# Narrow attention: filling the stacks from SBUF directly instead of through a DRAM scratch

### What is the reference?

```python
x = x + _L0_attn_a_ref(_layernorm(x), ...)   # stage L0a, hyperbolic, not touched
x = x + _L0_ffn_ref(_layernorm(x), ...)      # stages F, MOE
x = x + _L0_attn_b_ref(_layernorm(x), ...)   # stage L0b
x = x + _L0_ffn_ref(_layernorm(x), ...)      # stages F, MOE
x = x + _L1_attn_a_ref(_layernorm(x), ...)   # stage L1a, heads of 64, not touched
x = x + _L1_ffn_ref(_layernorm(x), ...)      # stage Q
x = x + _L1_attn_b_ref(_layernorm(x), ...)   # stage L1b
x = x + _L1_ffn_ref(_layernorm(x), ...)      # stage Q

# the attention of L0b; F and L1b have the same core
q, k, v = jnp.split(jnp.einsum('btd,ed->bte', x, Wqkv), 3, axis=-1)     # 16 heads of 8
scores = jnp.einsum('bhqd,bhkd->bhqk', q, k) / sqrt(8)
weights = softmax(where(causal, scores, -inf), axis=-1)
y = jnp.einsum('bhqk,bhkd->bhqd', weights, v)
return jnp.einsum('btd,ed->bte', y.reshape(B, T, 128), Wout)
```

### What was edited?

The scratch, its two writes and the semaphore `parts_out` go away in the narrow attention. Each of the 24 DMAs of a stack now reads 64 partitions of `parts` (512 bytes in each) and writes the same 8 partitions of the stack (4 KB in each); the order of the elements is the same. Whoever waited for `parts_out` before overwriting a buffer of `parts` (ScalarE, GpSimd) now waits until the stack of two sequences ago has landed.

```diff
-        parts_out, st_in = sem("parts_out"), [sem(f"stacks_in{i}") for i in range(NSTACK)]
+        st_in = [sem(f"stacks_in{i}") for i in range(NSTACK)]
...
+        def parts_free(eng, j):
+
+            if j >= 2:
+                eng.wait_ge(st_in[(j - 2) % NSTACK], 16 * NIN * ((j - 2) // NSTACK + 1))
+
...
                     sp.wait_ge(parts_ready, j + 1)
                     if j >= 2:
                         sp.wait_ge(st_in[(j - 2) % NSTACK], 16 * NIN * ((j - 2) // NSTACK + 1))
-                    for half in range(2):
-                        sp.dma_start(scr[par, half].rearrange("a p t -> p a t"),
-                                     parts[:, par, :, half * T:(half + 1) * T]).then_inc(parts_out, 16)
                     sp.wait_ge(e_ready, UN * (j - NSTACK + 1))
-                    sp.wait_ge(parts_out, 32 * (j + 1))
                     for i in range(NBLK):
                         for hh in range(2):
                             at = HALF * hh + 8 * i
                             for dst, part, half in ((qst, QPART[i], 0), (kst, KPART[i], 1)):
-                                src = scr[par, half, part].rearrange("(h d c) t -> h d c t", h=2, d=8)
-                                sp.dma_start(dst[buf][at:at + 8, :, :], src[hh]).then_inc(st_in[buf], 16)
+                                src = parts[HALF * hh:HALF * hh + HALF, par, part, half * T:(half + 1) * T]
+                                sp.dma_start(dst[buf][at:at + 8, :, :], src).then_inc(st_in[buf], 16)
...
-                sp.wait_ge(parts_out, 32 * NB)
...
-                    pool.wait_ge(parts_out, 32 * (j - 1))
+                    parts_free(pool, j)
...
-                    act.wait_ge(parts_out, (j - 1) * 32)
+                    parts_free(act, j)
```

More of the change, by code:

```diff
@@ L368, in attention_stage @@
         rinv_ready, bo_added = sem("rinv_ready"), sem("bo_added")
-        scr = g.scratch
         a_frame = {0: [("x", 0, FRONT)], 1: [("pv", 3, -1)], 2: [("w", 1, -2)], 3: [("pv", 0, 0)],
```

### What does the profiler show before the change?

How to read it: one execution, slowest core, us unless ns; L and a number is a source line. 1 busy time by engine, 2 the same in 40 slices (tenths; PEclk the granted TensorE clock), 3 DMA queues, 4 the chain that set the end, 5 groups by cost and what they waited for, 6 DMA issues and landing times. The chain is left out here.

```text
span 3613.6 us, 66912 instructions
## 1 busy us (share of the span) xinstructions
PE 2761.8 (76%) x21298; PEld 1713.8 (47%) x21298; DVE 2358.4 (65%) x5596; ACT 1930.4 (53%) x4611; POOL 1902.7 (53%) x2717
## 2 busy tenths in 40 slices
PE   1566556666558879858857887979999999758877
PEld 0343333343324446524433445646767777634446
DVE  2677777777557748845636765876566666556655
ACT  0788888888626641125525662104455444525546
POOL 5777777777644311055554422116555555765547
PEclk9967776667679989969968998989999999869989
DMA  2222222122033300034313320010000000024310
GB/s 56 43 37 53 43 37 53 43 37 53 10 72 71 71 25 1 3 74 75 69 36 70 72 50 21 1 41 1 0 0 0 0 0 0 14 49 75 75 37 25
DMA packets 166252, 135.17 MB, mean 37 GB/s; under 512 B 24720, under 2 KB 150480, under 8 KB 165712
## 3 DMA queue, kind: packets, MB, share of 16 engines
q1 hardware_dynamic: 165968, 131.65, 18.1%
HBM read 90.14 MB, written 39.85 MB: 36 GB/s over the span
## 5 line engine op out<-in xcount | busy, mean ns | idle before, releaser
L754 DVE TENSOR_REDUCE s_negmax<-s_S 128x4 f32<-128x1024 f32 (+1 forms) x512 | 549.8, 1087 | 259.9 <-PE s_S L630 130.7
L688 ACT ACTIVATE s_probsT<-s_S 128x1024 f32<-128x1024 f32 (+1 forms) x512 | 466.6, 918 | 331.2 <-PE s_S L651 328.7
L1516 POOL TENSOR_TENSOR s_ww<-s_ww,s_dd 128x512 f32<-128x512 f32 (+1 forms) x128 | 249.0, 1946 | 178.0 <-ACT s_ww L1705 174.3
L957 POOL TENSOR_TENSOR s_probs<-s_probs,s_rinv 128x512 f32<-128x512 f32 (+1 forms) x128 | 188.4, 1472 | 249.2 <-DVE s_rinv L1211 246.6
L224 POOL TENSOR_TENSOR rstd<-rstd,neghalf 128x8 f32<-128x8 f32 (+3 forms) x36 | 76.3, 2120 | 409.6 <-DVE rstd L206 344.5
L1100 ACT ACTIVATE s_probs<-s_S,s_negmax 128x256 f32<-128x256 f32 (+1 forms) x512 | 209.5, 434 | 146.4 <-DVE s_negmax L1201 146.4
L526 POOL TENSOR_SCALAR_AFFINE_SELECT s_probsT<-s_probsT 128x512 f32<-128x512 f32 x256 | 162.5, 639 | 235.6 <-ACT s_probsT L688 233.1
L2043 PE MATMUL s_Y<-s_w,s_hid 128*128 128x512 f32 x512 | 230.3, 592 | 0.0
L651 PE MATMUL s_S<-s_qst,s_kst 51*128 51x256 bf16 (+1 forms) x2048 | 187.9, 264 | 48.8 <-DVE s_negmax L754 28.7
L1201 DVE TENSOR_REDUCE s_negmax<-s_S 128x4 f32<-128x512 f32 (+1 forms) x128 | 122.4, 956 | 133.2 <-PE s_S L1043 130.1
L1732 ACT ACTIVATE s_probs<-s_probs,s_low 128x256 f32<-128x256 f32 (+1 forms) x512 | 189.7, 441 | 29.7 <-DVE s_low L1870 29.7
(11 more groups left out here) (331 smaller groups left out, 7460.9 us busy)
## 6 DMA issues: line engine op xcount, KB each, us to landing
s_kst<-scratch SPq DMA_DIRECT2D x1152, 32.0 KB
scratch<-s_parts SPq DMA_DIRECT2D x128, 192.0 KB, 2.3
s_qst<-scratch SPq DMA_DIRECT2D x768, 32.0 KB
scratch<-s_parts SPq DMA_DIRECT2D x32, 384.0 KB, 3.1
s_qst<-scratch SPq DMA_DIRECT2D x192, 64.0 KB
X<-x SPq DMA_DIRECT2D x4, 512.0 KB, 6.2
s_qst<-s_mT SPq DMA_DIRECT2D x128, 12.0 KB
s_w<-moe_w SPq DMA_DIRECT2D x2, 1024.0 KB, 5.0
```

What stands on the lines that cost most here:

```text
L688: nc.scalar.activation(probsT[:, p % PRING, :, 0:n], scores_view("e", p)[:, :, 0:n], ACT.Exp).then_inc(exp_done, 1)
L754: v_.tensor_reduce(out=negmax[:, j % 2, t, :, 2 * c4:2 * c4 + 2], in_=view, axis=AX, op=ALU.max, negate=True).then_inc(max_ready, 1)
L957: nc.gpsimd.tensor_tensor(pr, pr, rinv[:, r, :].unsqueeze(2).broadcast_to([P, HC, nk]), ALU.mult).then_inc(norm_done, 1)
L1516: nc.gpsimd.tensor_tensor(x, x, dd[:, u % DRING, 0:nk], ALU.add).then_inc(arg_ready, 1)
```

### How long did it take before?

| | |
|---|---|
| median of 3 runs | 3614.17 us (3610.62 to 3614.93) |
| the profiled execution's own time, and its span | 3615.27 us, 3613.6 us |
| PE, DVE, ACT, POOL busy | 76%, 65%, 53%, 53% of the span |
| mean granted TensorE clock | 0.874 |
| DMA packets, bytes | 166252, 135.17 MB |
| of these under 512 B, under 2 KB, under 8 KB (cumulative) | 24720, 150480, 165712 |
| HBM read, written | 90.14 MB, 39.85 MB |
| scratch<-s_parts x128, 192 KB each, median from issue to landing | 2.3 us |
| s_kst<-scratch x1152 and s_qst<-scratch x768, 32 KB each (L0a's k stacks are among them) | no time to landing given |

### What did the forecast say?

SyncE's queue was to outlast the frame: 168 us over the frames plus up to 14 us at each of four stage starts, less what waits hide, taken as about 180 us: 3790 us, between 3600 and 3850.

### What happened to the run time?

Slower: a run takes 3.2% more time than it did.

The changed kernel takes 3729.66 us (median of 4 runs, 3724.09 to 3733.79) against 3614.28 us for the kernel before (one run more than in the table above): 1.0321 times, 95% interval 1.0308 to 1.0334, or 115 us slower. The profiled execution has a span of 3732.0 us.

What follows compares the result with a forecast made beforehand.

Steps and rivals of the forecast that it cites:

- The form: SyncE queue: SBUF to SBUF, many short source partitions into few long ones, holds it 0.70 us an issue, against 0.30 from scratch.
- two readings: SyncE queue: 0.70 us an issue carries over to the 24 stack DMAs, or belongs to the maxima's 24 and 3 partitions.
- a loop of two frames: Narrow stages: stack 17.9, maxima 1.5, landing about 3, frame 16 to 17.4 us; about 19.4 to 20 us a frame.
- The stack's 24 issues: SyncE queue: 24 x 0.745 = 17.9 us a stack instead of 10.9.
- The landing of the maxima: Narrow stages, between the maxima's issue and the transposed scores: about 3 us in the loop.
- The frames: About 14 frames in each of four stages: +2.6 us each in F, +3.4 us in causal ones, 168 us.
- The starts of the stages: Four narrow stages: three slow fills before the first maxima add up to 14 us a stage.
- The argument for a faster kernel: SyncE queue: 64 to 8 partitions issues at 0.3 to 0.45 us; about 3600 to 3607 us; chance of faster 0.30.
- Its own worry: Stack DMAs: four times the packets, 1536 of 512 bytes a sequence, could eat the gain; chance of the same 0.12.

### Why was the prediction right, and where its size was off?

The prediction said slower, 3790 us, inside 3600 to 3850; the kernel took 3729.66 us. It forecast about 180 us more and there were 115.

**The main cause.** One issue of a DMA with SBUF on both sides holds the SyncE queue for 0.613 us; from the DRAM scratch it was 0.296 us. With 24 of them a sequence, the queue spends 15.7 us on a stack, and the DMAs that carry the maxima stand behind them in program order. TensorE's transposed scores wait for those maxima. The frame was 17.4 us in F and 16.23 and 16.38 us in the two causal stages; it becomes 19.05 us on average in the first F (1061.52 to 1271.04, 11 frames) and 18.2 us in L0b (1643.17 to 1824.98, 10 frames). Three runs show it. The way through DRAM with seven idle 2 KB issues a sequence took 3736.92 us: holding the queue costs all that the change costs, with the old transfers. The change with the maxima issued before the last six stack DMAs took 3685.78 us: order alone gives 44 us back. The direct way with half the issues from the fifth sequence on, the same bytes and 512-byte pieces but into a tile that nobody reads, took 3644.92 us, with the old frames back to the hundredth.

**The form was read right, its reason was not.** The prediction took the price from the one kind of DMA in the trace that went from SBUF to SBUF, the maxima's, at 0.70 us, and left two readings open: many short partitions into few long ones, or the 24-to-3 partitions of that DMA. It is neither. With 8 partitions of 4 KB on both sides, the shape of the kernel before but from SBUF, an issue still took 0.625 us and the kernel 3752.19 us; with 64 pieces of 512 bytes to 64 partitions 24 issues still took 15.7 us. DMAs with one side in DRAM had medians of 0.30 to 0.46 us, but for the eight of 512 KB that load x and store the result (0.39 to 1.6 us) and one load of a bias (0.70 us). Why the two sides in SBUF cost more at issue was not tried. That the price held without its reason is in part luck.

**The terms that were mis-sized.** The prediction added up a loop of two frames: a stack's issues, the maxima's issue, their landing and one frame of TensorE. In F that was 17.9 + 1.5 + 3 + 17.4 = 39.8 us. Five such loops of the changed kernel in the first F, from one stack's first issue to that of the stack after the next (1083.97 to 1275.02), took 38.2 us each:

- The stack's 24 issues took 16.3 us, not 17.9. The forecast had a pitch of 0.745 us, from the maxima's 0.70; the pitch measured 0.656 and 15.7 to 15.8 us a stack, and single issues that were stretched (1.48 us at 1125.32, 1.35 us at 1136.03) add 0.5 us on average.
- The landing of the maxima took 1.5 us, not 3. In the frames of the kernel before the transposed scores start 2.9 us behind the issue's end, but there TensorE is busy with other work and doesn't wait for the DMA.
- From the first transposed score of a sequence to the last it took 17.8 us, and another 1.0 us went until the next stack was issued: 18.8 us where 17.4 were put. This part has a cost that the sum left out, that of the clock (below).

In F the forecast of about 20 us a frame was thus only 1 us too high: the errors partly cancel, and that is luck. In the causal stages it said 19.4 us, the queue's own time for a stack and its maxima; this time is 17.5 us, still more than a frame of 16.23 or 16.38 us, and the frames measured 18.2 us in L0b. The forecast also put the old causal frame at 16.0 us, an average in which the shorter frames at a stage's ends are counted. The frames gave 87 us where 168 were summed. The starts of the stages were put at 14 us each and measured 6.9, 8.9, 7.0 and 9.5 us, 32.4 in all. In the first F three stacks, issued without a rest, took 47.8 us (996.12 to 1043.93), where the writes, landings and reads of three took 40.9 us before (998.43 to 1039.32); at 17.9 us a stack the difference would have been about 13. Lastly, 168 and four times 14 are 224 us, and the forecast took about 180, with no more reason for the 44 us between than that waits hide some.

**The cost of the clock, which the sum left out.** TensorE stands still while it waits for the maxima, and behind several of these waits its granted clock fell to half, the 1.2 GHz level. Between 1061 and 1274 us, in the first F, it did so five times, for 3.4 to 6.8 us; in the kernel before once, for 3.4 us at 1064. Two neighbouring sequences of the changed kernel show what it costs, each from its first transposed score to its last (stretch, length, PE busy and instructions, granted clock, DMA share, GB/s):

```profile
1141.80:1160.45 18.65, 16.68 (x149) 0.82 0.18 44
1161.77:1177.85 16.08, 13.97 (x150) 1.00 0.19 48
```

The first comes behind a wait of 2.74 us for the maxima and has 6.8 us at half clock in it (1142.9 to 1149.7); the second has none, and 16.08 us is also what the kernel before takes. The other sequences of this F go the same way: 17.4 to 18.9 us with such a spell, 15.9 to 16.1 without one. As the next stack isn't issued before the transposed scores are done, this time stands in the loop. Over the four stages the sequences' transposed scores took 39 us more than before, nearly all of it in those with a spell. That is an estimate from above of the clock's share in the 119.6 us of the stages, since in the causal stages some of it may hide behind the queue. The spells follow from the waits, as far as the runs show: the kernel with the idle issues, with the same waits, has them too (a granted clock of 0.94 from 1064 to 1240 us, where the changed kernel has 0.93 and the kernel before 0.99), and with half the issues, where the frames have no such wait, it is 0.99 again.

**The argument for a faster kernel** was that the new DMAs would issue in 0.3 to 0.45 us as the other DMAs do. They did not. Its own worry, that 1536 pieces of 512 bytes a sequence would load the DMA engines, was turned round: in a stretch of the first F (1064 to 1240 us) their busy share fell from 0.36 to 0.18, and with 4 KB rows from SBUF it was 0.31. Nor were they four times the packets: the two writes of before had moved 512-byte pieces too, and the queue went from 165968 packets to 200784, 544 more a sequence. The Trainium skill, in "DMA: Bandwidth & Descriptors", section "Why small descriptors are slow (HBM only)", says that transfers between SBUF and SBUF don't suffer from small pieces. By that the trace agrees: 0.18 with 512-byte pieces, 0.31 without.

**What the removed work was worth.** The two writes and the 2.8 us until they had landed were never on the path in the frames: SyncE went through them with time to spare and then waited, 227.2 us in all, for the maxima that ScalarE makes; after the change this wait is 108.4 us. With half the issues and without the writes the frames were 17.40 and 16.23 us, the same as with them. Taking them away bought nothing that the frame could use, and the time was spent again, and more, on issues.

### What carries over to other kernels?

The queue that issues DMAs is a resource of its own: it counts as no engine's busy time, so add its durations up per frame and compare them with the frame before a change adds, lengthens or reorders issues. If a small, late DMA that the next step waits for stands behind a batch in the same queue, the length of that batch is on the path; it can be cut by fewer, larger DMAs or by another order (34 us and 72 us above the kernel before instead of 115), and a fifth fewer bytes didn't help here. A wait that it causes can cost more than its length, as TensorE came out of several of these waits at half clock. A detour through DRAM that is off the path may be cheaper than the direct way, if the direct way is dearer at issue.

### What did the runs show of the hardware that was not expected?

- An issue from SyncE held the queue for 0.60 to 0.63 us in five kinds of DMA with both sides in SBUF (medians): 64 pieces of 512 bytes to 8 partitions 0.613, 64 to 64 partitions 0.597, 128 pieces in one DMA 0.607, 64 pieces of 32 bytes 0.614, 8 rows of 4 KB 0.625. The number, the size and the form of the pieces hardly mattered; only the maxima's, from 24 partitions to 3, was longer, at 0.70 to 0.76. From DRAM it was 0.296 us for 8 rows of 4 KB, and 0.40 to 0.46 us for the writes to DRAM. The Trainium skill, in "SBUF — State Buffer", section "The DMA setup-cost knee (why "@ 1 MiB" ≠ asymptote)", has most of a transfer's fixed time in its completion and a smaller part, of about 50 ns and a few hundred ns, in its setup. The issues of 0.30 and 0.61 us here are of that size, but double with where the source lies, and they set the time, as they take the queue one behind the other.
- Rows of 4 KB from SBUF kept the DMA engines busier than the same bytes in 512-byte pieces: 16.9% of the span in 114768 packets, against 12.4% in 200784.
- Now and then one issue is stretched by 0.2 to 1.5 us, in the kernel before too (a maximum of 1.761 us for one that takes 0.296). A queue with slack hides it. What stretches it was not tried.
- Behind waits of 1.1 to 2.7 us for the maxima TensorE's granted clock fell to the 1.2 GHz level for 3.4 to 6.8 us in the first F, and the matmuls of such a sequence took up to 2.8 us longer than in the kernel before. Not every such wait was followed by it: behind one of 1.12 us at 1180.35 the clock stayed full.
